# First V products from six 128 KB pieces, the identity loaded later, a warm-up on zeros

## The chip, the core and the metric

The kernel runs on one core of one Trainium2 chip. The metric is the device time of one execution in microseconds (us); lower is better. The engines are named as the profile names them: PE (TensorE matmul; PEld is its weight load), DVE (VectorE), ACT (ScalarE), POOL (GpSimd) and SP (SyncE, which issues all DMAs here).

## What is computed

One gated cross-attention layer with a feed-forward layer behind it, for 8 sequences of 128 rows and a model width of 512, in float32:

```python
x = x + tanh(g_xattn) * attention(layernorm(x), ctx, ctx, mask, wq, wk, wv, wo)   # 32 query heads, 8 key/value heads, 128 wide, rotary
x = x + tanh(g_ffn) * swiglu(layernorm(x), W_gate, W_up, W_down)                  # hidden width 1376
```

Inside the attention, queries come from the normalised x, keys and values from the context `ctx` (8 x 128 x 512), keys and queries are rotated, and the softmax runs under a mask that is all ones in this case's data.

## The kernel before

Every large product is made in three passes: each operand is split into a rounded high part (`_hi`, a copy on ACT into float32r) and a low rest (`_lo`, a subtraction on DVE or POOL), and PE adds hi*hi, hi*lo and lo*hi (`product`, lines 468 to 470). So nothing can be multiplied until it was loaded by SP, copied by ACT and subtracted by DVE or POOL. The order of the work is written out by hand, one list for each engine; the engines meet at semaphores.

At the start the lists are, with `c(b)` for the context of sequence b, `v(0,m)` for half m of the value weights of the first pair of heads, `k`, `q` for key and query weights, `x(b)` for the rows of sequence b:

- SP issues, in this order, the identity `idn` (64 KB), c(0), v(0,0), v(0,1), c(1) to c(3), k, x(0) to x(3), c(4) to c(7), the rotary tables, the four q, x(4) to x(7), the mask, and more weights. Each of the named blocks but the identity (64 KB) and the mask (512 KB) has 256 KB. None of these first loads waits for anything.
- PE waits for the identity, makes 8 products of it with itself (`keep_clock`, `WARM = 8`; two matmul records each), then `project_v(0, 0)` to `(0, 3)`, the first rotary unit `project_rope((0, 0, 0))` (keys, from k and c(0) to c(3)), `project_v(0, 4)` and `(0, 5)`, the transposes of the normalised rows 0 and 1 (`first_transpose_x`, line 487), `project_v(0, 6)`, `(0, 7)`, the transposes 2 and 3, `project_rope((0, 1, 0))`, and then the query units. A `project_v` has 12 matmuls of 256 columns, a `project_rope` 12 of 512. Each `project_v` waits for its context's low part and for both halves of the value weights.
- ACT splits (high part) c(0), v(0,0), v(0,1), c(1), c(2), c(3), k, then copies V of sequences 0 and 1 out of PSUM (`take_v`, line 859), then c(4), V 2, c(5), V 3, c(6), c(7), then writes the normalised rows 0 and 1 (`first_row`, line 801), swaps halves for the first rotary unit (lines 852, 853), and so on.
- DVE makes the low parts of c(0), v(0,0), v(0,1), c(2), k, then V low parts and row statistics (`ln_stat`, line 1084) in turn, `ln_moments`, `ln_add_eps`, then c(5), V 3, and the first rotation (line 1150).
- POOL makes the low parts of c(1), c(3), c(4), then the first layer-norm scale (`ln_scale`, lines 1415 and 1418, which `first_row` waits for), then c(6) and c(7).

Weights pass through a ring of 7 slots (`raw`); block n waits for the low part of block n - 7. After this start the kernel runs 64 units of attention and 11 chunks of the feed-forward layer, in which the PE list is the longest.

Of the kernel before, what the change touches and what calls it, by code (L numbers as in the profile page):

```python
# [5 lines left out]
P = 128  # L6
# [3 lines left out]
ACT = mybir.ActivationFunctionType  # L10
# [4 lines left out]
WARM = 8  # L15
RING = 7
# [8 lines left out]
def gated_cross_attention_block(  # L25
# [104 lines left out]
    dve_blocks = [("v", 0, 0), ("v", 0, 1), ("k", 0, 0)] + [("o", 0, h) for h in range(HPG)]  # L130
    pool_blocks = [blk for blk in blocks if blk not in dve_blocks]

    with ExitStack() as ctx:
# [115 lines left out]
        ident_in, tables_in, mask_in, gates_in = sem("ident_in"), sem("tables_in"), sem("mask_in"), sem("gates_in")  # L249
        x_in = [sem(f"x_in{b}") for b in range(B)]  # L250
# [35 lines left out]
        C_DVE = (0, 2, 5)  # L286
        C_POOL = tuple(b for b in range(B) if b not in C_DVE)

# [7 lines left out]
        def c_raw(b):  # L296
            return q_rot[:, b // HALF, b % HALF, :]

# [51 lines left out]

        def weight_split(blk):

            if blk in dve_blocks:
                return w_lo_dve_ok, dve_blocks.index(blk) + 1
            return w_lo_ok, pool_blocks.index(blk) + 1
# [4 lines left out]
        def _(sp):  # L360
            def load_c(b):
                sp.dma_start(c_raw(b), ctx_t[b].rearrange("p k r -> p (k r)")).then_inc(c_in[b], 16)
# [43 lines left out]

            sp.dma_start(idn[:, :], ident).then_inc(ident_in, 16)
            load_c(0)
            load_w(("v", 0, 0))
            load_w(("v", 0, 1))  # L410
            for b in range(1, HALF):
                load_c(b)
            load_w(("k", 0, 0))
            for b in range(HALF):
                load_x(b)
# [49 lines left out]
        def _(pe):  # L465
# [15 lines left out]
            def keep_clock(products):  # L481
                for _ in range(products):
                    pe.matmul(bank[3][:, 0:P], idn[:, :], idn[:, :], start=True, stop=True)
# [22 lines left out]
            def project_v(pair, b):  # L506
                n = pair * B + b
                if pair == 0:
                    context_ready(b)
                    weights_ready(("v", 0, 1))  # L510
                    if b >= 4:
                        pe.wait_ge(v_lo_ok, b - 3)
                    ps = ps_v_first[b % 4]
                else:
                    weights_ready(("v", pair, 1))
                    pe.wait_ge(v_lo_ok, n)
                    ps = ps_v
                for k in range(KC):
                    mm = product(ps[:, 0:2 * P], (part(c_hi, b)[:, k, :], part(c_lo, b)[:, k, :]),
                                 (wv_hi[:, k, :], wv_lo[:, k, :]), k == 0, k == KC - 1)  # L520
# [142 lines left out]
            pe.wait_ge(ident_in, 16)  # L663
# [5 lines left out]
            project_v(0, 5)  # L669
            first_transpose_x(0)  # L670
# [79 lines left out]
        def _(act):  # L750
# [3 lines left out]

            def split_w(blk):
                n = block_no[blk]
                kind, i, m = blk
                act.wait_ge(w_in[n % RING], 16 * (n // RING + 1))
# [128 lines left out]
            split_c(0)  # L887
            split_w(("v", 0, 0))
            split_w(("v", 0, 1))
# [176 lines left out]
        def _(dve):  # L1066
# [3 lines left out]
            def split_c(b):  # L1070
                dve.wait_ge(c_hi_ok, b + 1)
                sub(part(c_lo, b), chunks(c_raw(b)), part(c_hi, b)).then_inc(c_lo_dve_ok, 1)

            def split_w(blk):
                n = block_no[blk]
                dve.wait_ge(w_hi_ok, n + 1)
# [51 lines left out]
            def weight_sums(f, which):  # L1128
                up, gate = block_no[("up", f, 0)], block_no[("gate", f, 0)]
                dve.wait_ge(w_in[up % RING], 16 * (up // RING + 1))  # L1130
                dve.wait_ge(w_in[gate % RING], 16 * (gate // RING + 1))
# [64 lines left out]

            split_c(0)
            split_w(("v", 0, 0))
            split_w(("v", 0, 1))
            split_c(2)  # L1200
# [197 lines left out]
        def _(pool):  # L1398
# [3 lines left out]
            def split_c(b):  # L1402
                pool.wait_ge(c_hi_ok, b + 1)
                sub(part(c_lo, b), chunks(c_raw(b)), part(c_hi, b)).then_inc(c_lo_ok, 1)

            def split_w(blk):
                n = block_no[blk]
                pool.wait_ge(w_hi_ok, n + 1)
# [51 lines left out]
            split_c(1)  # L1460
            split_c(3)
# [117 lines left out]
```

## Time and profile before

| | us |
|---|---|
| median of 3 runs (lowest, highest) | 736.61 (735.49, 737.22) |
| the profiled execution: its own time | 737.46 |
| the profiled execution: span from the first to the last instruction | 735.6 |
| busy in it: PE, PEld, DVE, ACT, POOL | 721.2, 610.5, 470.9, 485.9, 385.7 |

The profiled execution is one run with the hardware profiler on. Its span leaves out 1.86 us of the execution around the instructions. A row of the timeline has start, duration, engine, line, operation, what it writes and reads, and, in brackets, how long the engine had been idle before it and what ended that. A row of several instructions has their count behind an x, and its duration runs from the start of the first to the end of the last.

### The profile page before, as it was taken

The numbers are of one execution on the slowest core, as the hardware profiler recorded it, in microseconds if no ns is written. First come the engines' busy times: TensorE is split into PE (matmuls) and PEld (weight loads), VectorE is DVE, ScalarE is ACT, GpSimd is POOL, SyncE is SP. The second block draws the span as 40 slices with busy tenths as digits, with TensorE's granted clock in tenths as the row PEclk, the third lists the DMA queues.
The fourth block names the chain that finished last, engine by engine and source line by source line (L and its number), as shares of the span: only waits on it lengthen the run. The fifth ranks groups of instructions, "written<-read, shape, count | busy, mean of one in ns | idle before, by whom it ended". The sixth has DMA issues, their size and how long they took to land. (4 is left out here: it accounts for less than half of the span.)

```text
span 735.6 us, 11440 instructions
## 1 busy us (share of the span) xinstructions
PE 721.2 (98%) x3622; PEld 610.5 (83%) x3622; DVE 470.9 (64%) x832; ACT 485.9 (66%) x1327; POOL 385.7 (52%) x330
## 2 busy tenths in 40 slices
PE   7999999999999999999999999999998999999998
PEld 7977888888888888888888888888776788888876
DVE  5777666656576665556566565567687976768731
ACT  5889887767687775767787576767877654433331
POOL 3747565444465552546565354534587645445343
PEclk9999999999999999999999999999999999999999
DMA  8413433323333313333332323123553133222231
GB/s 311 150 30 115 145 126 99 92 91 97 100 119 116 112 59 99 106 97 116 124 105 89 111 88 115 49 68 95 164 170 117 33 96 101 72 87 58 72 129 58
DMA packets 69995, 76.85 MB, mean 104 GB/s; under 512 B 7856, under 2 KB 41264, under 8 KB 69936
## 3 DMA queue, kind: packets, MB, share of 16 engines
q1 hardware_dynamic: 69936, 76.12, 32.8%
q8 instruction: 30, 0.49, 0.3%
q14 instruction: 29, 0.24, 0.1%
HBM read 57.21 MB, written 18.87 MB: 103 GB/s over the span
## 5 line engine op out<-in xcount | busy, mean ns | idle before, releaser
L1436 POOL TENSOR_TENSOR q_rot<-rope_c,rope_s 128x512 f32<-128x512 f32 x64 | 82.8, 1294 | 172.1 <-DVE rope_s L1155 172.1
L1150 DVE TENSOR_TENSOR rope_c<-bank,tables 128x512 f32<-128x512 f32 x80 | 55.3, 691 | 150.3 <-ACT swap L853 150.3
L852 ACT ACTIVATE swap<-bank 64x512 f32<-64x512 f32 x80 | 47.7, 596 | 111.1 <-PE bank L470 110.8
L468 PE MATMUL bank<-xn_hi,wq_hi 128*128 128x512 f32 x256 | 102.4, 400 | 0.0
L468 PE MATMUL bank<-wo_hi,ot_hi 128*128 128x512 f32 x256 | 100.0, 391 | 1.2 <-issue 1.2
L469 PE MATMUL bank<-xn_lo,wq_hi 128*128 128x512 f32 x256 | 100.0, 391 | 0.0
L470 PE MATMUL bank<-xn_hi,wq_lo 128*128 128x512 f32 x256 | 99.8, 390 | 0.0
L469 PE MATMUL bank<-wo_lo,ot_hi 128*128 128x512 f32 x256 | 99.7, 390 | 0.0
L470 PE MATMUL bank<-wo_hi,ot_lo 128*128 128x512 f32 x256 | 99.7, 389 | 0.0
L866 ACT ACTIVATE prob<-bank,nmax 128x128 f32<-128x128 f32 x256 | 89.9, 368 | 2.3 <-DVE nmax L1174 2.2
L874 ACT ACTIVATE prob<-prob,rinv 128x128 f32<-128x128 f32 x240 | 77.0, 394 | 12.8 <-DVE rinv L1178 12.8
L1400 POOL TENSOR_TENSOR pt_lo<-pt_raw,pt_hi 128x512 fp32r<-128x512 f32 x60 | 77.5, 1291 | 5.3 <-ACT pt_hi L881 5.3
L547 PEld LDWEIGHTS bank<-k_rot,q_rot 128*128 128x128 f32 x512 | 66.6, 191 | 4.8
L547 PE MATMUL bank<-k_rot,q_rot 128*128 128x128 f32 x512 | 67.0, 274 | 0.0
L468 PEld LDWEIGHTS bank<-wo_hi,ot_hi 128*128 128x128 f32 x256 | 48.1, 188 | 12.5 <-issue 2.6
L1400 POOL TENSOR_TENSOR wv_lo<-raw,wv_hi 128x512 fp32r<-128x512 f32 x28 | 36.2, 1292 | 41.5 <-ACT wv_hi L791 41.5
L1155 DVE TENSOR_TENSOR rope_s<-swap,tables 128x512 f32<-128x512 f32 x80 | 57.3, 716 | 0.0
L470 PEld LDWEIGHTS bank<-xn_hi,wq_lo 128*128 128x128 f32 x256 | 48.1, 188 | 10.2
L470 PEld LDWEIGHTS bank<-wo_hi,ot_lo 128*128 128x128 f32 x256 | 48.1, 188 | 10.0
L469 PEld LDWEIGHTS bank<-wo_lo,ot_hi 128*128 128x128 f32 x256 | 48.1, 188 | 9.8
L468 PEld LDWEIGHTS bank<-xn_hi,wq_hi 128*128 128x128 f32 x256 | 48.3, 189 | 9.2 <-DVE rope_c L1150 0.7
L469 PEld LDWEIGHTS bank<-xn_lo,wq_hi 128*128 128x128 f32 x256 | 48.3, 189 | 8.3
(199 smaller groups left out, 1800.5 us busy)
## 6 DMA issues: line engine op xcount, KB each, us to landing
p_scratch<-turned SPq DMA_DIRECT2D x64, 256.0 KB, 2.0
pt_raw<-p_scratch SPq DMA_DIRECT2D x256, 64.0 KB, 2.0
raw<-in_w_ffn SPq DMA_DIRECT2D x55, 256.0 KB, 2.7
raw<-in_wq SPq DMA_DIRECT2D x32, 256.0 KB, 2.9
raw<-in_wo SPq DMA_DIRECT2D x32, 256.0 KB, 3.0
q_rot<-in_ctx_t SPq DMA_DIRECT2D x8, 256.0 KB, 5.8
raw<-in_wv SPq DMA_DIRECT2D x8, 256.0 KB, 2.7
raw<-in_wk SPq DMA_DIRECT2D x8, 256.0 KB, 2.8
```

The lines of the kernel that those rows point to most:

```text
L468: pe.matmul(out_ps, lh, rh, start=first, stop=False)
L469: pe.matmul(out_ps, lh, rl, start=False, stop=False)
L470: return pe.matmul(out_ps, ll, rh, start=False, stop=last)
L547: mm = pe.matmul(ps_s[u % 2][:, h * P:(h + 1) * P], q_rot[:, half, h, r], k_rot[:, half, r], start=True, stop=True)
L852: act.activation(swap[0:P // 2, n % 2, :], ps[P // 2:P, :], ACT.Copy)
L866: e = act.activation(prob[:, u % 2, h, :], ps_s[u % 2][:, h * P:(h + 1) * P], ACT.Exp, bias=nmax[:, u % 4, h:h + 1], scale=-1.0, accum_out ...
L874: e = act.activation(p1, p1, ACT.Copy, scale=rinv[:, u % 4, h:h + 1])
L1150: dve.tensor_tensor(heads(rope_c[:, n % 2, :]), heads(ps_rope[n % 2][:, :]), over_heads(cos_k if unit[2] == 0 else cos_q), ALU.mult).then_ ...
L1155: dve.tensor_tensor(heads(rope_s[:, n % 2, :]), heads(swap[:, n % 2, :]), over_heads(sin_k if unit[2] == 0 else sin_q), ALU.mult).then_inc ...
L1400: return pool.tensor_tensor(out_lo, whole, f32(hi), ALU.subtract)
L1436: pool.tensor_tensor(rotated(unit), rope_c[:, n % 2, :], rope_s[:, n % 2, :], ALU.add).then_inc(rot_ok, 1)
```

## The change

- The first context block c(0) and the two halves of the value weights are loaded as six DMAs of 128 KB in the order of `PIECES`: w0, c(0) chunks 0 and 1, w1, c(0) chunks 2 and 3, w2, w3. Each has a semaphore of its own, is copied by ACT and subtracted by DVE by itself, and the four inner steps of `project_v(0, 0)` wait for 2, 3, 5 and 6 finished pieces in turn.
- The identity is loaded behind k; PE waits for it ahead of the first transposes.
- The warm-up multiplies zeros, which DVE writes into a part of `rope_c` as its first instruction (`silence`), and has 9 products for 8.
- DVE makes the low parts of c(1), c(3) and c(5) (c(0), c(2), c(5) before), POOL those of c(2), c(4), c(6), c(7).
- The counts that other engines wait for are shifted to match.

```diff
--- before.py
+++ after.py
@@ -12,7 +12,7 @@
 LN_EPS = 1e-5
 MASKED = -1e9
 NO_BOUND = 3e38
-WARM = 8
+WARM = 9
 RING = 7
 AHEAD = 5
 BLK = 32
@@ -127,8 +127,8 @@
     blocks += last_weights
     block_no = {blk: n for n, blk in enumerate(blocks)}
     assert len(block_no) == len(blocks)
-    dve_blocks = [("v", 0, 0), ("v", 0, 1), ("k", 0, 0)] + [("o", 0, h) for h in range(HPG)]
-    pool_blocks = [blk for blk in blocks if blk not in dve_blocks]
+    dve_blocks = [("k", 0, 0)] + [("o", 0, h) for h in range(HPG)]
+    pool_blocks = [blk for blk in blocks if blk not in dve_blocks and blk[:2] != ("v", 0)]
 
     with ExitStack() as ctx:
         def sb(name, shape, dt=F32):
@@ -247,6 +247,8 @@
         hid_late, u4 = swap[:, 1, :], q_rot[:, 1, 3, :]
 
         ident_in, tables_in, mask_in, gates_in = sem("ident_in"), sem("tables_in"), sem("mask_in"), sem("gates_in")
+        silence_ok, piece_hi_ok, piece_lo_ok = sem("silence_ok"), sem("piece_hi_ok"), sem("piece_lo_ok")
+        piece_in = [sem(f"piece_in{n}") for n in range(6)]
         x_in = [sem(f"x_in{b}") for b in range(B)]
         c_in = [sem(f"c_in{b}") for b in range(B)]
         w_in = [sem(f"w_in{n}") for n in range(RING)]
@@ -283,8 +285,12 @@
             sem(n) for n in ("hid_hi_ok", "hid_lo_ok", "late_hi_ok", "late_lo_ok"))
         dn_done, y_done, y_ok = sem("dn_done"), sem("y_done"), sem("y_ok")
 
-        C_DVE = (0, 2, 5)
-        C_POOL = tuple(b for b in range(B) if b not in C_DVE)
+        C_DVE = (1, 3, 5)
+        C_POOL = tuple(b for b in range(1, B) if b not in C_DVE)
+
+        PIECES = (("w", 0), ("c", 0), ("w", 1), ("c", 1), ("w", 2), ("w", 3))
+
+        silence = rope_c[:, 0, 0:P]
 
         def f32(ap):
             return ap.bitcast(F32)
@@ -295,6 +301,15 @@
 
         def c_raw(b):
             return q_rot[:, b // HALF, b % HALF, :]
+
+        def piece(n):
+
+            kind, k = PIECES[n]
+            if kind == "w":
+                c = slice(k % 2 * 2 * P, (k % 2 + 1) * 2 * P)
+                return raw[:, k // 2, c], wv_hi[:, k, :], wv_lo[:, k, :]
+            c = slice(2 * k, 2 * k + 2)
+            return chunks(c_raw(0))[:, c, :], part(c_hi, 0)[:, c, :], part(c_lo, 0)[:, c, :]
 
         def chunks(ap):
             return ap.rearrange("p (k r) -> p k r", k=KC)
@@ -348,8 +363,14 @@
             at = SIDE + f % 2 * SIDE_COLS + n * HB
             return slice(at, at + HB)
 
+        def arrived(n):
+
+            return w_in[n % RING], 16 * (n // RING + (n % RING > 1))
+
         def weight_split(blk):
 
+            if blk[:2] == ("v", 0):
+                return piece_lo_ok, 3 * (blk[2] + 1)
             if blk in dve_blocks:
                 return w_lo_dve_ok, dve_blocks.index(blk) + 1
             return w_lo_ok, pool_blocks.index(blk) + 1
@@ -358,6 +379,11 @@
 
         @block.sync
         def _(sp):
+            def load_piece(n):
+                kind, k = PIECES[n]
+                of = wv[0, k // 2][:, k % 2 * 2 * P:(k % 2 + 1) * 2 * P] if kind == "w" else ctx_t[0][:, 2 * k:2 * k + 2, :]
+                sp.dma_start(piece(n)[0], of).then_inc(piece_in[n], 16)
+
             def load_c(b):
                 sp.dma_start(c_raw(b), ctx_t[b].rearrange("p k r -> p (k r)")).then_inc(c_in[b], 16)
 
@@ -404,13 +430,12 @@
                 sp.wait_ge(y_ok, b + 1)
                 sp.dma_start(out[b], acc[:, b, :]).then_inc(out_stored, 16)
 
-            sp.dma_start(idn[:, :], ident).then_inc(ident_in, 16)
-            load_c(0)
-            load_w(("v", 0, 0))
-            load_w(("v", 0, 1))
+            for n in range(len(PIECES)):
+                load_piece(n)
             for b in range(1, HALF):
                 load_c(b)
             load_w(("k", 0, 0))
+            sp.dma_start(idn[:, :], ident).then_inc(ident_in, 16)
             for b in range(HALF):
                 load_x(b)
             for b in range(HALF, B):
@@ -480,7 +505,7 @@
 
             def keep_clock(products):
                 for _ in range(products):
-                    pe.matmul(bank[3][:, 0:P], idn[:, :], idn[:, :], start=True, stop=True)
+                    pe.matmul(bank[3][:, 0:P], silence, silence, start=True, stop=True)
 
             def transpose_x(b, rows, ps):
                 for k in range(KC):
@@ -506,8 +531,9 @@
             def project_v(pair, b):
                 n = pair * B + b
                 if pair == 0:
-                    context_ready(b)
-                    weights_ready(("v", 0, 1))
+                    if b >= 1:
+                        context_ready(b)
+                        weights_ready(("v", 0, 1))
                     if b >= 4:
                         pe.wait_ge(v_lo_ok, b - 3)
                     ps = ps_v_first[b % 4]
@@ -516,6 +542,8 @@
                     pe.wait_ge(v_lo_ok, n)
                     ps = ps_v
                 for k in range(KC):
+                    if n == 0:
+                        pe.wait_ge(piece_lo_ok, (2, 3, 5, 6)[k])
                     mm = product(ps[:, 0:2 * P], (part(c_hi, b)[:, k, :], part(c_lo, b)[:, k, :]),
                                  (wv_hi[:, k, :], wv_lo[:, k, :]), k == 0, k == KC - 1)
                 mm.then_inc(v_done, 1)
@@ -660,13 +688,14 @@
                 if f < FC - 1:
                     mm.then_inc(dn_done, 1)
 
-            pe.wait_ge(ident_in, 16)
+            pe.wait_ge(silence_ok, 1)
             keep_clock(WARM)
             for b in range(4):
                 project_v(0, b)
             project_rope((0, 0, 0))
             project_v(0, 4)
             project_v(0, 5)
+            pe.wait_ge(ident_in, 16)
             first_transpose_x(0)
             first_transpose_x(1)
             project_v(0, 6)
@@ -752,10 +781,15 @@
                 act.wait_ge(c_in[b], 16)
                 act.activation(part(c_hi, b), chunks(c_raw(b)), ACT.Copy).then_inc(c_hi_ok, 1)
 
+            def split_piece(n):
+                whole, hi, _ = piece(n)
+                act.wait_ge(piece_in[n], 16)
+                act.activation(hi, whole, ACT.Copy).then_inc(piece_hi_ok, 1)
+
             def split_w(blk):
                 n = block_no[blk]
                 kind, i, m = blk
-                act.wait_ge(w_in[n % RING], 16 * (n // RING + 1))
+                act.wait_ge(*arrived(n))
                 if kind == "v" and i >= 1:
                     act.wait_ge(v_done, i * B)
                 elif kind == "k" and i >= 1:
@@ -884,9 +918,8 @@
                 act.wait_ge(o_done, u + 1)
                 act.activation(by_quarter(ot_hi[:, u % 2, :]), quarters(ps_o[:, :]), ACT.Copy).then_inc(ot_hi_ok, 1)
 
-            split_c(0)
-            split_w(("v", 0, 0))
-            split_w(("v", 0, 1))
+            for n in range(len(PIECES)):
+                split_piece(n)
             split_c(1)
             split_c(2)
             split_c(3)
@@ -1068,12 +1101,17 @@
                 return dve.tensor_tensor(out_lo, whole, f32(hi), ALU.subtract)
 
             def split_c(b):
-                dve.wait_ge(c_hi_ok, b + 1)
+                dve.wait_ge(c_hi_ok, b)
                 sub(part(c_lo, b), chunks(c_raw(b)), part(c_hi, b)).then_inc(c_lo_dve_ok, 1)
+
+            def split_piece(n):
+                whole, hi, lo = piece(n)
+                dve.wait_ge(piece_hi_ok, n + 1)
+                sub(lo, whole, hi).then_inc(piece_lo_ok, 1)
 
             def split_w(blk):
                 n = block_no[blk]
-                dve.wait_ge(w_hi_ok, n + 1)
+                dve.wait_ge(w_hi_ok, n - 1)
                 sub(weight(blk, False), raw[:, n % RING, :], weight(blk, True)).then_inc(w_lo_dve_ok, 1)
 
             def ln_stat(b, total):
@@ -1127,8 +1165,8 @@
 
             def weight_sums(f, which):
                 up, gate = block_no[("up", f, 0)], block_no[("gate", f, 0)]
-                dve.wait_ge(w_in[up % RING], 16 * (up // RING + 1))
-                dve.wait_ge(w_in[gate % RING], 16 * (gate // RING + 1))
+                dve.wait_ge(*arrived(up))
+                dve.wait_ge(*arrived(gate))
                 if f >= 1:
                     dve.wait_ge(*weight_split(("gate", f - 1, 0)))
                 u, g = raw[:, up % RING, :], raw[:, gate % RING, :]
@@ -1194,10 +1232,11 @@
                 dve.scalar_tensor_tensor(out=acc[:, b, :], in0=ps_wo[:, :], scalar=gate_tanh[:, 0:1],
                                          in1=acc[:, b, :], op0=ALU.mult, op1=ALU.add).then_inc(acc_ok, 1)
 
-            split_c(0)
-            split_w(("v", 0, 0))
-            split_w(("v", 0, 1))
-            split_c(2)
+            dve.memset(silence, 0.0).then_inc(silence_ok, 1)
+            for n in range(len(PIECES)):
+                split_piece(n)
+            split_c(1)
+            split_c(3)
             split_w(("k", 0, 0))
             split_v(0, 0)
             ln_stat(0, 0)
@@ -1400,12 +1439,12 @@
                 return pool.tensor_tensor(out_lo, whole, f32(hi), ALU.subtract)
 
             def split_c(b):
-                pool.wait_ge(c_hi_ok, b + 1)
+                pool.wait_ge(c_hi_ok, b)
                 sub(part(c_lo, b), chunks(c_raw(b)), part(c_hi, b)).then_inc(c_lo_ok, 1)
 
             def split_w(blk):
                 n = block_no[blk]
-                pool.wait_ge(w_hi_ok, n + 1)
+                pool.wait_ge(w_hi_ok, n - 1)
                 src = {"up": raw[:, n % RING, HB:DM], "gate": s_sums}.get(blk[0], raw[:, n % RING, :])
                 sub(weight(blk, False), src, weight(blk, True)).then_inc(w_lo_ok, 1)
 
@@ -1457,8 +1496,7 @@
 
             pool.memset(minus_half[:, :], -0.5).then_inc(half_ok, 1)
             pool.wait_ge(half_ok, 1)
-            split_c(1)
-            split_c(3)
+            split_c(2)
             split_c(4)
             ln_scale(0, HALF, 1)
             split_c(6)
```

## Rows read from the trace of the kernel before

**Rows 1.** The timeline of the SP queue, first loads (start, time to issue).

```profile
0.72 0.39 SPq L407 DMA_DIRECT2D idn<-in_ident  x1
1.17 0.42 SPq L362 DMA_DIRECT2D q_rot<-in_ctx_t  x1
1.64 0.90 SPq L383 DMA_DIRECT2D raw<-in_wv  x2
2.58 1.38 SPq L362 DMA_DIRECT2D q_rot<-in_ctx_t  x3
...
6.73 2.32 SPq L362 DMA_DIRECT2D q_rot<-in_ctx_t  x4
```

**Rows 2.** The DMA view of three short stretches: KB each, us from issue to landing.

```profile
q_rot<-in_ctx_t SPq DMA_DIRECT2D x1, 256.0 KB, 2.8
idn<-in_ident SPq DMA_DIRECT2D x1, 64.0 KB, 1.8
...
raw<-in_wv SPq DMA_DIRECT2D x1, 256.0 KB, 4.8
q_rot<-in_ctx_t SPq DMA_DIRECT2D x1, 256.0 KB, 5.0
...
q_rot<-in_ctx_t SPq DMA_DIRECT2D x1, 256.0 KB, 6.2
```

**Rows 3.** The timeline of PE: warm-up, first products, first rotary unit, transposes 2 and 3.

```profile
2.57 3.78 PE L483 MATMUL bank<-idn 128*128 128x128 f32 x16 [2.57 <-DMA idn<-in_ident]
8.44 0.55 PE L468 MATMUL bank<-wv_hi,c_hi 128*128 128x256 f32 x1 [2.08 <-DVE wv_lo L1068]
...
11.56 0.35 PE L470 MATMUL bank<-wv_hi,c_lo 128*128 128x256 f32 x1
11.76 0.28 PE L468 MATMUL bank<-wv_hi,c_hi 128*128 128x256 f32 x1
...
15.70 0.40 PE L468 MATMUL bank<-c_hi,wk_hi 128*128 128x512 f32 x1
...
25.07 1.04 PE L487 MATMUL bank<-idn,prob 128*128 128x128 f32 x8
```

**Rows 4.** The timeline of ACT: V copies, context splits and normalised rows.

```profile
13.30 0.62 ACT L753 ACTIVATE c_hi<-q_rot 128x512 fp32r<-128x512 f32 x1
14.46 0.38 ACT L859 ACTIVATE v_hi<-bank 128x256 fp32r<-128x256 f32 x1 [0.54 <-PE bank L470]
...
18.32 1.52 ACT L801 ACTIVATE prob<-acc,shift,rstd 128x512 f32<-128x512 f32 x2 [0.99 <-POOL shift L1418]
...
23.11 1.53 ACT L801 ACTIVATE prob<-acc,shift,rstd 128x512 f32<-128x512 f32 x2
```

**Rows 5.** The timeline of DVE: low parts, the fourth row's statistics, a rotation.

```profile
4.63 0.69 DVE L1068 TENSOR_TENSOR c_lo<-q_rot,c_hi 128x512 fp32r<-128x512 f32 x1 [4.63 <-ACT c_hi L753]
...
8.88 1.30 DVE L1068 TENSOR_TENSOR c_lo<-q_rot,c_hi 128x512 fp32r<-128x512 f32 x1 [0.59 <-ACT c_hi L753]
...
15.30 0.68 DVE L1084 BATCH_NORM_STATS2 stats<-acc 128x6 f32<-128x512 f32 x1
...
30.48 0.68 DVE L1150 TENSOR_TENSOR rope_c<-bank,tables 128x512 f32<-128x512 f32 x1
```

**Rows 6.** The timeline of POOL: low parts of context, layer-norm scale.

```profile
8.35 2.96 POOL L1400 TENSOR_TENSOR c_lo<-q_rot,c_hi 128x512 fp32r<-128x512 f32 x2 [7.53 <-ACT c_hi L753]
...
16.61 1.39 POOL L1415 TENSOR_TENSOR rstd<-vareps,minus_half 128x4 f32<-128x4 f32 x1 [1.32 <-DVE vareps L1093]
```

**Rows 7.** Busy time in two stretches (length; PE, PEld, DVE, ACT, POOL; clock, DMA).

```profile
18.32:24.64 6.32, 6.32 (x55) 6.28 (x54) 3.47 (x7) 6.26 (x12) 4.49 (x4) 1.00 0.86 315
8.44:15.70 7.26, 7.26 (x48) 7.26 (x49) 6.16 (x9) 3.86 (x8) 4.16 (x3) 1.00 1.07 383
```

**Rows 8.** The timeline of PE: the fourth rotary unit starts; transposes 6 and 7.

```profile
31.41 0.39 PE L468 MATMUL bank<-xn_hi,wq_hi 128*128 128x512 f32 x1
...
38.55 1.22 PE L487 MATMUL bank<-idn,prob 128*128 128x128 f32 x8 [0.65 <-DVE xn_lo L1068]
```

## The prediction

> **What bounds the kernel now.** I read the page first: by its busy times (the table above) PE works 721.2 of 735.6 us and the next engine, ACT, 485.9. So nearly every microsecond that PE starts sooner comes off the end, unless another engine takes it back. Then I read the first 40 us engine by engine, since the change touches nothing behind them.
>
> PE's timeline has two holes at the start [rows 3]. It waits 2.57 us for the identity, multiplies it for 3.78 us, and stands still for 2.08 us until the last half of the value weights is split. The first product starts at 8.44. From there to the transposes at 25.07 PE has no hole; a window over 8.44 to 15.70 shows it busy all 7.26 us, with the DMA engines full at 383 GB/s [rows 7]. What released PE at 8.44 is a load: the second wv block is issued near 2.1 and takes 4.8 us, to 6.9 [rows 1, 2]; ACT's 0.63 and DVE's 0.69 us follow.
>
> Of the clock, the view's column says 1.00 throughout, but the spacing of the products says otherwise [rows 3]: 14 intervals from 8.44 to 11.56 are 0.22 us each, and 33 from 11.76 to 15.70 are 0.119. That is the step from the 1.2 to the 2.4 GHz level near 11.7. Ahead of it PE had worked without a break since 8.44; the 3.78 us on the identity had not raised it, for there 16 records take 0.236 us each, and the products behind the hole are still slow.
>
> **The change part by part.**
>
> *Zeros for the identity.* PE no longer waits for a DMA but for a DVE memset of 128x128. No such memset is in the trace; a DVE pass over 128x512 takes 0.69 us [rows 5], so it lies between 0 and 0.69, and I take a quarter, 0.2. SP's first instruction runs at 0.72 [rows 1]; taking the same for DVE, PE starts near 0.95. Nine products are 18 records of 0.236 us: the zeros end near 5.2 instead of 6.35.
>
> *The pieces.* Issues are 0.46 us apart [rows 1], so six pieces go out from 0.72 to 3.0. A 64 KB load took 1.8 us to land, the first 256 KB load 2.8 [rows 2]; a straight line gives 2.1 for 128 KB. So they land near 2.8, 3.3, 3.7, 4.2, 4.7 and 5.1. That is the lower bound. The upper one is what the second wv block met, 6.9, with 64 KB less ahead of it: 6.8. ACT takes about 0.35 per piece (half of 0.62, or 0.38 as for 256 columns of V [rows 4]) and DVE about the same, so the last inner step of `project_v(0, 0)` may start at 5.9 to 7.6, and the first three run behind the zeros from 5.2 on. The product ends near 6.6 to 8.0; before, at 11.0 (12 x 0.22 behind 8.44). The extra work (six copies and subtractions for three, five more waits) falls on ACT and DVE while they waited for DMAs before 6.9; without that cover it would be some 0.4 us.
>
> *Next late: the other contexts.* c(1) landed at 2.58 + 5.0 = 7.6 [rows 1, 2]. It has 768 KB ahead of it now and had 832, so I leave it there. ACT 0.63 and DVE 0.69 make `project_v(0, 1)` start near 8.9. At the fast clock its 12 products take 1.43: 10.3. c(2) lands some 0.6 later and goes through POOL, 1.48 us as two took 2.96 [rows 6]: 10.3 too. `project_v(0, 2)` ends at 11.8, c(3) on DVE beside POOL (1.30 [rows 5]) is ready at 10.8, and `project_v(0, 3)` ends at 13.2. The rotary unit behind it began at 15.70 [rows 3]: **PE gains 2.5 us here** with the fast clock. Had the loads no queue at all (last piece at 5.1, c(1) 0.7 later), it would be 4.2.
>
> *Identity moved behind k, loads moved.* The identity lands with k near 9.7 and is needed at the first transposes, after 18. Cover: more than 8 us. Every load behind the pieces is issued about 0.8 us later, but at 8.44 to 15.70 the DMA engines are full, so the landing is set by bytes and not by issue; the bytes ahead of x(0) are the same. I cost it at 0, with 0.6 either way.
>
> *What doesn't move: c(4).* It is issued at 6.73 and lands 6.2 later, at 12.9 [rows 1, 2]. In ACT's list c(4) stands ahead of `take_v(0, 2)`. Before, ACT split c(4) at 13.30 and took V 2 at 14.46, when PE delivered it [rows 4]. Now PE delivers at 11.8, but ACT is held by c(4) until 12.9 + 0.6 = 13.5: only 1.0 us sooner. Everything that hangs on it goes 1.0 sooner: the fourth statistics on DVE (15.30), POOL's power (16.61), the shift, ACT's first normalised row (18.32 to 17.3) [rows 4 to 6]. From 18.32 to the end of rows 2 and 3 at 24.64 [rows 4] ACT is busy 6.26 of 6.32 us [rows 7]: a fixed chain, now ending near 23.6. PE's transpose 3 needs its last row; it began half a group behind 25.07, at 25.6 [rows 3]. Now it can begin at 23.7. **So PE keeps 1.9 of its 2.5 us.** By the bounds of c(4)'s landing (0.6 earlier or later) this is 1.3 to 2.5.
>
> *Behind that.* The same ACT chain, 1.0 sooner, feeds the layer norm and the rotation of 30.48 on DVE; the fourth rotary unit on PE follows it at 31.41, 0.25 behind its end [rows 5, 8]. So PE may be held there to some 1.3. But at 38.55 PE waited 0.65 us for a low part [rows 8], whose chain runs through ACT from PE's third rotary unit, and that one is 1.9 ahead; PE then waits less. I take the loss as given back: 0, at most 0.6. The later kernel follows PE and shifts whole.
>
> **Sum.** 1.9 us (1.3 to 2.5) off the profiled execution's own 737.46: 735.6. That execution is 0.85 above the median. If its excess lies in the start, which the change evens out, the median gains 1.05; if elsewhere, 1.9. No row says which; I take 1.7, nearer to the second, because the other 700 us have more room for such an excess: **736.6 - 1.7 = 734.9**.
>
> A rule against the change: the Trainium skill, DMA: Bandwidth & Descriptors, Rules for kernel authors, tells to coalesce small transfers, and its bandwidth table has 138 GB/s at 64 KB and 341 at 1 MB. By 138 GB/s the pieces would end near 8 and the gain fall to about 0.5, an estimate from that page. The trace has both sides: slow first loads [rows 2] and 383 GB/s in 256 KB loads later [rows 7]; rival 1 prices it from the rows.
>
> **The rivals.** A difference below 0.2% (1.5 us) is about what a measurement of this kernel cannot tell from no change.
>
> 1. *Pieces are slow and push the stream.* Between the first two loads 192 KB more took 1.0 us longer [rows 2], 197 GB/s; at that rate 768 KB take 4.0 us, and c(1) to c(4) come 0.5 to 1.4 later. Each us of c(4) costs one of the 1.9: 0.5 to 1.4 gained, 735.2 to 736.1. Against it: from 8.44 on the same queue moved 383 GB/s [rows 7], and the straight line of 2.1 us per piece has room for the issue's 0.46. Chance 0.15.
> 2. *Hidden anyway.* ACT's c(4) and the normalised rows hold the start, and the timed runs of before were mostly less held than the profiled one (735.49 exists): 0 to 0.7, near 736.3. For it: the excess of 0.85. Chance 0.17.
> 3. *Loads meet no queue.* If the pieces land by 5.1 and c(4) a microsecond sooner, PE's 4.2 is cut to 2.9 by the rows: 733.7. Chance 0.13.
> 4. *The clock rises late: the slower side.* PE now has zeros to 5.2, products with waits between pieces, and gaps near 7 and 8.5. If the level stays at 1.2 GHz, a project_v costs 2.6 instead of 1.43 us; each us at that level costs 0.46. With a rise at 11.7 as before PE gains 1.3 (735.3). A rise at 14.5 brings it to nothing, and behind 17.8 the kernel is slower by over 1.5 (738 or more). For it: 3.78 us of work and a hole did not raise it. Against: PE's unbroken work from 0.95 to 5.9 is longer than the 3.3 us that preceded the rise before. The Trainium skill, TensorE: Matmul & The Clock Gate, part 1, says that the number of slow products varies from run to run and that one shouldn't fit to a count; no run shown here tests that. Chance 0.07 for slower, and 0.08 for a rise near 11.7, at 735.3.
>
> **How the numbers follow.** The forecast, a gain held by c(4) near 1.7, has 0.40. Faster by over 0.2%: seven tenths of the forecast (0.28), rival 3 (0.13) and some of the slow pieces and of the late rise (0.09) make 0.50. Slower by over 0.2%: rival 4's share of 0.07. The rest, 0.43, is the same. The range reaches from rival 3 (733.6) to the hidden case (736.6); the slower case and some of the edges stay outside.
>
> **What would show it.** The first PE row near 1.0 with 18 records; the first product near 5.2; pieces landing 2.1 us behind issue (slow: over 3); spacing 0.119 at `project_v(0, 1)` (rival 4: 0.22); c(4) splitting near 12.9 with `take_v(0, 2)` right behind; `first_row` near 17.3; transposes 2 and 3 near 23; the wait of 0.65 shorter. I am wrong if c(4) lands a microsecond off, if PE stands still ahead of `project_v(0, 1)` beyond 9.5, or if the clock is low there.

## The result, and the profile after

| | before | after |
|---|---|---|
| median (lowest, highest), us, 20 runs each | 736.60 (735.49, 737.65) | 737.71 (736.28, 739.27) |
| ratio, 95% interval | | 1.0017 [1.0011, 1.0023] |
| median span | 734.9 (35 runs beside the experiments) | 735.3 |
| median of the time around the span (time less span) | 1.87 | 2.58 |
| profiled execution: span | 735.6 | 735.5 |

The forecast was 1.7 us less; the kernel became 1.1 us slower. The third and fourth rows split the loss: 0.4 in the span and 0.7 around it. The 0.4 is unsure by itself (the span of before is of other executions); what the pieces cost is read from the experiments.

The timeline of TensorE after, excerpts: zeros, first products, the two waits, the first rotary unit, transposes 2 and 3, the fourth rotary unit, transposes 6 and 7.

```profile
1.04 4.21 PE L508 MATMUL bank<-rope_c 128*128 128x128 f32 x18 [1.04 <-DVE rope_c L1235]
4.90 0.56 PE L493 MATMUL bank<-wv_hi,c_hi 128*128 128x256 f32 x1
...
6.96 0.30 PE L495 MATMUL bank<-wv_hi,c_lo 128*128 128x256 f32 x1
7.11 0.28 PE L493 MATMUL bank<-wv_hi,c_hi 128*128 128x256 f32 x1
...
8.89 0.39 PE L493 MATMUL bank<-wv_hi,c_hi 128*128 128x256 f32 x1 [1.27 <-DVE c_lo L1101]
...
11.24 0.39 PE L493 MATMUL bank<-wv_hi,c_hi 128*128 128x256 f32 x1 [0.66 <-POOL c_lo L1439]
...
14.22 0.40 PE L493 MATMUL bank<-c_hi,wk_hi 128*128 128x512 f32 x1
...
23.90 1.35 PE L512 MATMUL bank<-idn,prob 128*128 128x128 f32 x8 [0.15 <-ACT prob L835]
...
31.01 0.50 PE L493 MATMUL bank<-xn_hi,wq_hi 128*128 128x512 f32 x1 [0.27 <-DVE rope_c L1188]
...
38.35 1.23 PE L512 MATMUL bank<-idn,prob 128*128 128x128 f32 x8 [0.72 <-DVE xn_lo L1101]
```

Against [rows 3, 8] the gain shrinks as one reads on: the first product is 3.5 us sooner, the first rotary unit 1.5 (14.22 for 15.70), transposes 2 and 3 1.2, the fourth rotary unit 0.4 and transposes 6 and 7 0.2. What was won is given back at the waits that the rows from 8.89 on have in brackets. (A bracket counts from the modelled end of the matmul before it, so the loss is somewhat more; the last wait was 0.65 before.)

The timeline of SP after:

```profile
0.72 0.39 SPq L385 DMA_DIRECT2D raw<-in_wv  x1
...
2.58 0.91 SPq L385 DMA_DIRECT2D raw<-in_wv  x2
3.52 1.38 SPq L388 DMA_DIRECT2D q_rot<-in_ctx_t  x3
...
8.10 1.99 SPq L388 DMA_DIRECT2D q_rot<-in_ctx_t  x4
```

Six issues take SP to 3.5, so c(1) is issued 0.94 later than in [rows 1] and c(4) 1.37 later. The DMA view of the short stretch around that issue of c(4) (x(3) falls into it too):

```profile
q_rot<-in_ctx_t SPq DMA_DIRECT2D x1, 256.0 KB, 5.8
```

c(4) lands at 8.10 + 5.8 = 13.9, a microsecond later than before (12.9 by [rows 1, 2]). The timelines of ScalarE and then of VectorE after show what that holds:

```profile
13.91 0.63 ACT L782 ACTIVATE c_hi<-q_rot 128x512 fp32r<-128x512 f32 x1 [2.36 <-DMA q_rot<-in_ctx_t]
14.45 0.37 ACT L893 ACTIVATE v_hi<-bank 128x256 fp32r<-128x256 f32 x1
...
18.21 1.52 ACT L835 ACTIVATE prob<-acc,shift,rstd 128x512 f32<-128x512 f32 x2 [1.56 <-POOL shift L1457]
```

```profile
10.44 1.30 DVE L1101 TENSOR_TENSOR c_lo<-q_rot,c_hi 128x512 fp32r<-128x512 f32 x1 [1.60 <-ACT c_hi L782]
...
13.52 1.27 DVE L1122 BATCH_NORM_STATS2 stats<-acc 128x6 f32<-128x512 f32 x2
14.85 0.42 DVE L1101 TENSOR_TENSOR v_lo<-bank,v_hi 128x256 fp32r<-128x256 f32 x1
15.19 0.68 DVE L1122 BATCH_NORM_STATS2 stats<-acc 128x6 f32<-128x512 f32 x1
```

ScalarE stands 2.36 us for c(4), takes V 2 at 14.45, as before (14.46, [rows 4]), and writes the first normalised row at 18.21 for 18.32. VectorE reaches the same point at the same time by a second chain: from the low part of c(3) at 10.44, also a late load, it works on to 14.8. Two chains end together in this execution, and both begin with loads.

The windows view over 3.0 to 9.0 us, of before, then after (columns as in [rows 7]; the last is GB/s):

```profile
3.00:4.50 1.50, 1.50 (x9) 1.50 (x9) 0.00 (x0) 0.53 (x1) 0.00 (x0) 1.00 1.14 373
4.50:6.00 1.50, 1.50 (x9) 1.50 (x8) 1.36 (x2) 0.73 (x2) 0.00 (x0) 1.00 0.85 268
6.00:7.50 1.50, 0.36 (x2) 0.06 (x1) 0.00 (x0) 0.56 (x1) 0.00 (x0) 1.00 0.86 302
7.50:9.00 1.50, 0.56 (x2) 0.59 (x3) 0.81 (x2) 1.43 (x4) 0.65 (x1) 1.00 0.97 365
```

```profile
3.00:4.50 1.50, 1.50 (x9) 1.50 (x9) 1.00 (x3) 1.35 (x4) 0.00 (x0) 1.00 0.78 253
4.50:6.00 1.50, 1.50 (x9) 1.50 (x9) 0.82 (x3) 0.86 (x3) 0.00 (x0) 1.00 0.99 288
6.00:7.50 1.50, 1.50 (x9) 1.28 (x8) 0.66 (x2) 0.23 (x2) 0.00 (x0) 1.00 1.00 292
7.50:9.00 1.50, 0.23 (x3) 0.12 (x2) 0.69 (x1) 0.61 (x1) 0.00 (x0) 1.00 0.97 284
```

While the pieces go out the DMA engines are 0.78 busy for 1.14. 128 KB in 0.47 us, the distance of two issues, is at most 280 GB/s. Over the four stretches the mean is 279 for 327 GB/s, though from 4.5 on the engines are busy 0.97 to 1.00. By 9.0 us 1.97 MB had been moved for 2.12.

**One sum to read all profiles by.** Before, the first normalised row starts at 18.32 and the span is 735.6: 717.3 behind it. After: 18.21 and 735.5, again 717.3. In the profiles of this study the difference stays at 717.1 to 717.5 (e12: 16.16 and 733.3; e14: 15.16 and 732.4), except for e2_zeros_alone (719.5), which lost 2 us more behind transposes 6 and 7. Transposes 6 and 7 start 20.1 to 20.4 us behind that row in all sixteen profiles, each time after a wait of 0.6 to 0.7. So in these profiles the start of that row sets the end; what TensorE gains beyond it is given back by transposes 6 and 7.

### The profile page after: what moved, and what is told of

The parts are those of the page before. It is cut to its first block and busy times, and to the rows that moved or that the text cites. A ratio compares the mean times of both kernels' runs of the same rounds, so it can differ in the third digit from the quotient of the medians.

```text
span 735.5 us, 11454 instructions
## 1 busy us (share of the span) xinstructions
PE 722.2 (98%) x3624; PEld 610.1 (83%) x3624; DVE 471.0 (64%) x837; ACT 486.5 (66%) x1330; POOL 384.5 (52%) x329
## 5 line engine op out<-in xcount | busy, mean ns | idle before, releaser
L908 ACT ACTIVATE prob<-prob,rinv 128x128 f32<-128x128 f32 x240 | 77.0, 394 | 12.9 <-DVE rinv L1216 12.8
L493 PEld LDWEIGHTS bank<-wo_hi,ot_hi 128*128 128x128 f32 x256 | 48.1, 188 | 12.6 <-issue 2.6
```

Source lines behind the costliest of these rows:

```text
L493: pe.matmul(out_ps, lh, rh, start=first, stop=False)
L908: e = act.activation(p1, p1, ACT.Copy, scale=rinv[:, u % 4, h:h + 1])
```

## The experiments

All are compared with the kernel before on the same chip. "Around" is the median time around the span, with the executions over 2.3 us; c(4) is where it landed and "row" where the first normalised row started, both in the profiled execution. Each diff is an excerpt of the run's edit; the remarks behind # are not in the code.

| run | median us | ratio, 95% | span | around (over 2.3) | c(4) | row |
|---|---|---|---|---|---|---|
| e1_before_again | 736.57 | 0.9996 [0.9987, 1.0005] | 734.7 | 1.87 (0 of 11) | 12.0 | 16.64 |
| e2_zeros_alone | 737.55 | 1.0009 [0.9997, 1.0020] | 734.7 | 2.50 (8 of 12) | 12.4 | 17.39 |
| e3_pieces_alone | 737.39 | 1.0007 [0.9998, 1.0016] | 735.6 | 1.81 (0 of 11) | 14.2 | 18.55 |
| e4_whole_loads | 736.66 | 0.9998 [0.9987, 1.0009] | 734.0 | 2.65 (7 of 12) | 12.4 | 16.73 |
| e5_rows_of_1k | 736.43 | 0.9998 [0.9986, 1.0010] | 734.25 | 2.65 (7 of 12) | 12.8 | 17.62 |
| e6_six_with_2k_rows | 738.48 | 1.0026 [1.0013, 1.0040] | 735.9 | 2.74 (8 of 12) | 14.1 | 18.43 |
| e7_before_nine | 736.64 | 0.9996 [0.9983, 1.0009] | 734.3 | 2.47 (7 of 12) | 12.5 | 18.14 |
| e8_zeros_identity_first | 737.32 | 1.0001 [0.9989, 1.0013] | 735.2 | 2.05 (0 of 12) | 12.4 | 18.39 |
| e9_eight_zeros | 737.08 | 1.0008 [0.9999, 1.0018] | 735.2 | 1.90 (0 of 11) | 13.6 | 17.96 |
| e10_two_queues | 736.50 | 0.9996 [0.9985, 1.0006] | 734.2 | 2.25 (6 of 12) | 12.5 | 16.80 |
| e11_c4_behind_v2 | 737.16 | 1.0004 [0.9993, 1.0014] | 734.8 | 2.29 (6 of 12) | 13.0 | 16.23 |
| e12_whole_eight_c4 | 735.23 | 0.9979 [0.9970, 0.9989] | 733.3 | 1.91 (0 of 11) | 12.3 | 16.16 |
| e13_transpose_twice | 737.71 | 1.0019 [1.0007, 1.0030] | 735.0 | 2.73 (12 of 12) | 12.6 | 17.62 |
| e14_c5_on_dve | 735.07 | 0.9979 [0.9968, 0.9989] | 733.2 | 1.90 (0 of 11) | 11.6 | 15.16 |

The kernel before itself had median spans of 734.9, 734.7, 734.9 and 734.7 in the four sets of runs, so differences of 0.2 in this column say nothing; the time around it was 1.82 to 1.93 in every execution. Three or four tenths are unsure too: the bare ninth product (e7) has 734.3. Only the profiled execution is known row by row, and it can be the best or the worst of its kernel.

The last two columns belong together. Where ScalarE waited for c(4) with V 2 behind it (the changed kernel, e3, e4, e6, e9, e10), the row follows c(4)'s landing by 4.3 us each time: 13.89 and 18.21, 14.23 and 18.55, 12.41 and 16.73, 14.10 and 18.43, 13.64 and 17.96, 12.47 and 16.80. In e1, with the lists of before, it is 4.6 us. In the first profile of before, e2, e5, e7, e8 and e13 TensorE delivered V 2 only after c(4) had been split, and the row follows ScalarE's copy of V 2 by 3.8 to 3.9 us. So with the first loads split whole the row hung on TensorE in every profile but e1's, and in the changed kernel it hangs on c(4).

**e1_before_again.** The kernel before, unchanged.

> The kernel before, unchanged, timed as if it were a change. Theory A (the loads behind the pieces land about 1 us later because of the change): c(4) is split near 13.3 and its last part lands near 12.9 again, the span lies near 735.6 and the time around the span near 1.9 us. Rival B (the late loads are chance; they differ from one execution to the next): c(4) lands anywhere from 12 to 14 here too. Rival C (time is lost around the span, not in it): the span is near 735.3 as in the changed kernel, and what lies around it is 1.9 us in nearly every execution, where the changed kernel has 2.6 to 2.9 in more than half of them.

Its profiled span is 733.9, that of the first profile 735.6, and 1.7 of the 1.7 lie ahead of the first row (16.64 and 18.32). So the 0.85 by which the first profiled execution was above the median lay in the start. The timeline of TensorE here shows what differs:

```profile
2.73 3.78 PE L483 MATMUL bank<-idn 128*128 128x128 f32 x16 [2.73 <-DMA idn<-in_ident]
7.03 0.36 PE L468 MATMUL bank<-wv_hi,c_hi 128*128 128x256 f32 x1 [0.52 <-DVE wv_lo L1068]
7.23 0.28 PE L469 MATMUL bank<-wv_lo,c_hi 128*128 128x256 f32 x1
7.34 0.28 PE L470 MATMUL bank<-wv_hi,c_lo 128*128 128x256 f32 x1
```

After a warm-up of the same length TensorE stood still for 0.52 us, not 2.08 [rows 3], so its first product is 1.4 us sooner. And the products are 0.12 apart from 7.23 on, the 2.4 GHz level, where [rows 3] has 0.22 up to 11.56: 14 intervals that are 0.10 longer make another 1.4. The records of the warm-up take 0.236 us each in both executions, so the forecast could not tell from them whether the level had risen. Then c(4), also sooner, was the last to come; ScalarE waited 1.22 us for it. So an early first product at the 2.4 GHz level, with which the forecast credits the change, comes in some executions of the kernel before too.

**e2_zeros_alone.** Before, with the zeros, nine products and the identity moved, the loads whole and awaited whole:

```diff
-WARM = 8
+WARM = 9
-            sp.dma_start(idn[:, :], ident).then_inc(ident_in, 16)   # first
+            sp.dma_start(idn[:, :], ident).then_inc(ident_in, 16)   # behind k
-                    pe.matmul(bank[3][:, 0:P], idn[:, :], idn[:, :], start=True, stop=True)
+                    pe.matmul(bank[3][:, 0:P], silence, silence, start=True, stop=True)
```

> Only the warm-up on zeros (9 products) and the later identity; contexts and weights are loaded and split whole as before. Theory A: the identity's 64 KB no longer stand ahead, the first product starts when the second wv half is split (7 to 8.5), c(4) lands near 12.8: within 0.5 us of the kernel before. Rival B: as the kernel before, 0 plus or minus 0.5. Rival C: if the memset, the extra semaphore or the later identity are what costs, it is slower by about 1 us already.

The span is that of before (734.7); the time around it is 2.50.

**e3_pieces_alone.** After, with the identity first and eight products of it, as before.

```diff
-WARM = 9
+WARM = 8
+            sp.dma_start(idn[:, :], ident).then_inc(ident_in, 16)   # ahead of the pieces
-                    pe.matmul(bank[3][:, 0:P], silence, silence, start=True, stop=True)
+                    pe.matmul(bank[3][:, 0:P], idn[:, :], idn[:, :], start=True, stop=True)
```

> Only the six pieces: the identity is loaded first and multiplied 8 times as before. Theory A: c(4) lands near 13.9 as in the changed kernel, first normalised row near 18.2, time 0.5 to 1.5 us over the kernel before. Rival B: no difference beyond 0.5 us, c(4) anywhere. Rival C: the time around the span is raised as in the changed kernel (eight more semaphores).

The span is 0.7 longer than before and the time around it not: the loss in the span belongs to the pieces, that around it to the other part. c(4) landed at 14.2.

**e4_whole_loads.** After, but three loads of 256 KB; the six splits stay.

```diff
-            for n in range(len(PIECES)):
-                load_piece(n)
+            sp.dma_start(raw[:, 0, :], wv[0, 0]).then_inc(piece_in[0], 16)
+            sp.dma_start(c_raw(0), ctx_t[0].rearrange("p k r -> p (k r)")).then_inc(piece_in[1], 16)
+            sp.dma_start(raw[:, 1, :], wv[0, 1]).then_inc(piece_in[4], 16)
```

> The changed kernel with c(0) and the two wv halves loaded as three DMAs of 256 KB, and still copied and subtracted in six pieces. Theory A: fewer and larger loads bring c(4) back to near 12.9; then the normalised rows start near 17.3 and the kernel is 1 us or more faster than the changed one, 0 to 1 faster than before. Rival B: as the changed kernel, plus or minus 0.5. Rival C: as the changed kernel, since nearly all the added semaphores are still there.

The span falls to 734.0. Rows of this kernel's windows view, same stretches:

```profile
3.00:4.50 1.50, 1.50 (x9) 1.50 (x9) 0.42 (x1) 0.42 (x1) 0.00 (x0) 1.00 0.90 285
4.50:6.00 1.50, 1.26 (x6) 0.96 (x6) 0.99 (x3) 1.44 (x5) 0.00 (x0) 1.00 0.96 329
6.00:7.50 1.50, 1.50 (x12) 1.31 (x10) 1.25 (x4) 0.95 (x3) 0.00 (x0) 1.00 1.00 340
7.50:9.00 1.50, 1.24 (x11) 1.22 (x11) 0.37 (x2) 1.28 (x3) 0.83 (x1) 1.00 1.05 375
```

Splitting in six costs nothing that shows; loading in six costs 1.3 us of span.

**e5_rows_of_1k.** Three DMAs again, two of them with rows of 1 KB, as the pieces have.

```diff
+            halves = wv[0].rearrange("m p r -> p m r")
+            sp.dma_start(raw[:, 0:2, 0:2 * P], halves[:, :, 0:2 * P]).then_inc(piece_in[0], 16)
+            sp.dma_start(c_raw(0), ctx_t[0].rearrange("p k r -> p (k r)")).then_inc(piece_in[1], 16)
+            sp.dma_start(raw[:, 0:2, 2 * P:4 * P], halves[:, :, 2 * P:4 * P]).then_inc(piece_in[2], 16)
```

> The changed kernel, with the first blocks in three DMAs of 256 KB, two of which move rows of 1 KB (the left and the right halves of both wv blocks), c(0) in rows of 2 KB. Row theory (the 1 KB rows are what delays the loads behind): c(4) lands at 13.5 or later, span near 735.3. Count theory (the number of DMAs is): c(4) near 12.4, span near 734.0, as with whole loads.

The span is 734.25. In the profile c(4) landed at 12.8; the row (17.62) follows V 2, which TensorE delivered only for 13.84, with a granted clock of 1.00 from 7 to 9 us and 0.54 from 9 to 11.

**e6_six_with_2k_rows.** Six DMAs again, each of 64 partitions with rows of 2 KB.

```diff
+                for half in range(2):
+                    rows = slice(half * P // 2, (half + 1) * P // 2)
+                    sp.dma_start(to[rows, :], of[rows, :]).then_inc(piece_in[2 * n + half], 16)
```

> The changed kernel, with the first blocks in six DMAs of 128 KB, each over 64 partitions in rows of 2 KB. Row theory: c(4) near 12.4, span near 734.0. Count theory: c(4) at 13.5 or later, span near 735.3. If 64 partitions are slow by themselves, the first blocks land later than 5.8 as well.

The short rows cost nothing that shows (734.25, beside 734.0); six DMAs with long rows cost 1.9 (735.9). In the timeline of SP e6's six take longer still to issue, 0.63 us each, and c(1) goes out at 4.53:

```profile
0.72 1.20 SPq L437 DMA_DIRECT2D raw<-in_wv  x2
1.98 1.23 SPq L437 DMA_DIRECT2D q_rot<-in_ctx_t  x2
3.25 1.24 SPq L437 DMA_DIRECT2D raw<-in_wv  x2
4.53 1.53 SPq L388 DMA_DIRECT2D q_rot<-in_ctx_t  x3
```

**e7_before_nine** and **e8_zeros_identity_first** take the other part apart: before with `WARM = 9` and nothing else; before with eight products of zeros, the identity still loaded first.

> The kernel before with 9 identity products for 8, nothing else. The time around the span is 1.87 us before, and 2.5 or more in most executions of every kernel with the zeros so far. If the length of PE's program is what does that, it is 2.5 or more here too and the kernel 0.6 us slower than before. If the zeros or the place of the identity do it, it stays at 1.9 and the kernel is within 0.3 us of before.

> The kernel before with the warm-up on zeros (8 products) while the identity is still the first load. If the early start of PE or the memset costs around the span, the time around it is 2.5 or more in most executions. If the later identity did, it is 1.9 here. Span: within 0.5 us of before (734.9), since the first product still waits for the second wv half.

The ninth product alone raises the time around the span to 2.46 to 2.94 in 7 of 12 executions; the other five have 1.85 to 1.92. Both groups have a median span of 734.3, with totals of 736.93 and 736.15: the time is added, not moved out of the span. The median of the whole is that of before all the same (736.64), since the span came out 0.4 lower. Zeros without the ninth product stay between 1.77 and 2.13.

**e9_eight_zeros.** After with `WARM = 8`.

> The changed kernel with 8 products of zeros for 9, so that PE's program is as long as before. If the program's length makes the time around the span, that is 1.9 us (2.6 in the changed kernel), the span stays near 735.3 and the time is near 737.1. If the early start of PE or the memset makes it, it stays at 2.6 and the time near 737.7.

The time around the span is 1.90 again, the span unchanged: the two losses are separate.

**e10_two_queues.** After; SP issues three of the pieces, ACT's queue the other three.

```diff
+            for n in range(1, len(PIECES), 2):
+                act.dma_start(piece(n)[0], of).then_inc(piece_in[n], 16)
```

> The changed kernel, with the six pieces issued by SP and ACT in turn, three each. Issue theory (six issues of 0.47 us each on one queue leave the DMA engines part empty and push every later load): c(4) lands near 12.4, as with three whole loads, and the span is near 734.0. Per-load theory (each of the six loads has a cost of its own on the DMA engines, whoever issues it): c(4) lands at 13.5 or later and the span stays near 735.3.

The timeline of ACT's queue, then of SP's:

```profile
0.72 0.89 ACTq L925 DMA_DIRECT2D q_rot<-in_ctx_t  x2
1.64 0.45 ACTq L925 DMA_DIRECT2D raw<-in_wv  x1
```

```profile
0.72 1.34 SPq L385 DMA_DIRECT2D raw<-in_wv  x3
2.10 1.38 SPq L388 DMA_DIRECT2D q_rot<-in_ctx_t  x3
```

The same six DMAs, c(1) issued at 2.10 instead of 3.52, and the span is 734.2. It is neither the pieces' size nor their number but their place on one queue, ahead of c(1) to c(4). By 9.0 us 2.19 MB had been moved here, 1.97 in the changed kernel and 2.33 in e4, although the stretch from 3.0 to 4.5 moved even less here (208 GB/s). Whether a second queue also moves bytes faster is not separated by this run, but e4 and e5 reach the same span with three issues on one queue. The Trainium skill, DMA: Bandwidth & Descriptors, Issuing engines are not separate DMA queues, says that issuing from several engines saves only the sequencer's time, usually small relative to the DMA. The trace agrees on what is saved; here, with 128 KB each, it was worth 1.1 us of span.

**e11_c4_behind_v2.** After; ACT takes V 2 ahead of c(4), VectorE makes the low part of c(4), GpSimd that of c(5).

```diff
-            split_c(4)          # ACT: now behind V 2
-        C_DVE = (1, 3, 5)
+        C_DVE = (1, 3, 4)
```

> The changed kernel with c(4) taken out of the way of the normalised rows: ACT takes V 2 ahead of c(4), DVE makes the low part of c(4), POOL that of c(5) behind the layer-norm scale. Chain theory (the landing of c(4) sets the first normalised row and through it the end): the first row starts near 16.7 for 18.2, and the span is 1.0 to 1.5 us below the changed kernel's 735.3. Rival (another wait takes its place at once, the landing of x(3) or POOL's list): the first row moves by less than 0.4 and the span by less than 0.3.

The first row started at 16.23 in the profiled execution, and over all executions the span fell by 0.5. In that profile c(4) was split at 12.97, a microsecond sooner than in the changed kernel's with the same six issues ahead of it, so only part of the row's 2.0 is the order's. VectorE's chain from c(3) is now the later one, and a new wait appears on TensorE, for c(5) behind GpSimd's layer-norm scale:

```profile
17.48 0.39 PE L493 MATMUL bank<-wv_hi,c_hi 128*128 128x256 f32 x1 [0.70 <-POOL c_lo L1439]
```

**e12_whole_eight_c4.** Whole loads (e4), eight products (e9) and the order of e11 together.

> Three whole loads split in six pieces, 8 products of zeros, c(4) behind V 2: what the runs so far point to, together. If the three parts add, the span is near 733.0 (734.0 with whole loads, 1 less by the order) and the time around it 1.9: 734.9, some 1.7 us faster than before. If the order only repeats what the whole loads gave, it is near 735.9.

735.23: faster than before by 0.21%, than the changed kernel by 0.34%. Span 733.3, around it 1.91.

**e13_transpose_twice.** Before with eight products; one transpose is made a second time.

```diff
+            pe.wait_ge(ln_rows, 1)
+            pe.transpose(ps_x_first[0][:, 0:P], rows_first[:, 0, 0:P], idn[:, :])
```

> The kernel before, with one of its transposes made a second time into the same place, late in TensorE's program, and nothing else changed: the eight warm-up products stay, and TensorE's program grows by a few records elsewhere. If the length of TensorE's program decides the time around the span, it is about 2.5 us in some half of the executions here too, and the median about 737.0 to 737.5 at a span of about 734.8. If the ninth warm-up product itself does it, the time around the span stays at 1.9 in all executions and the median at about 736.7.

The time around the span is 2.44 to 2.97 in all 12 executions, at a span as before. So it is not something that only the ninth product does. The first part of the page counts TensorE's instructions, here for before, this kernel, and after:

```profile
PE 721.2 (98%) x3622; PEld 610.5 (83%) x3622; DVE 470.9 (64%) x832; ACT 485.9 (66%) x1327; POOL 385.7 (52%) x330
```

```profile
PE 721.3 (98%) x3623; PEld 610.5 (83%) x3623; DVE 471.4 (64%) x832; ACT 486.4 (66%) x1327; POOL 386.2 (53%) x330
```

```profile
PE 722.2 (98%) x3624; PEld 610.1 (83%) x3624; DVE 471.0 (64%) x837; ACT 486.5 (66%) x1330; POOL 384.5 (52%) x329
```

Every kernel here with 3622 matmuls has 1.75 to 2.13 in all executions; those with 3623 or 3624 have 2.4 and more in half to all of them. The instructions of all engines together don't decide it: this kernel and e8 both have 11442, and e8 has no execution over 2.3.

**e14_c5_on_dve.** e12 with the low part of c(5) on VectorE, that of c(3) on GpSimd.

```diff
-        C_DVE = (1, 3, 4)
+        C_DVE = (1, 4, 5)
```

> The best kernel so far (pieces split from whole loads, eight zeros, the second V head split ahead of the fourth chunk), with the fifth chunk's low half made by VectorE instead of GpSimd, which takes the third. If TensorE's wait of 0.66 us for the fifth chunk's low half still counted, the span falls from 733.3 to about 732.7 and the time to about 734.6. If the wait behind it (the first rotary units) sets the time anyway, or GpSimd's third chunk makes a wait of its own, the time is 735.2 or up to 1 us more.

The wait for c(5) is gone, and the medians stay within 0.2 of e12 (735.07, 733.2): it no longer counted, since transposes 6 and 7 follow the first row. The profiled execution was the fastest of its eleven, and its row came at 15.16.

## Why the prediction was wrong

**Right.** The zeros start at 1.04 (0.95 said), the first product at 4.90 (5.2), the first four pieces land 2.2 us behind their issue as the lower bound had it (the last two 2.8, near 5.4 and 5.9 for 4.7 and 5.1), and the spacing falls to 0.12 us, the 2.4 GHz level, at 7.1, ahead of `project_v(0, 1)`. Rival 4 did not come. That c(4), V 2, the statistics, POOL's power and the first normalised row are the chain to watch was right as well: rival 2 had the place where the gain is hidden, but not its sign.

**Wrong: "the landing is set by bytes and not by issue … I cost it at 0, with 0.6 either way."** The 383 GB/s on which this stood are of 8.44 to 15.70, when the backlog was long. In the first 4 us there is none, and six issues of 128 KB feed at most 280 GB/s. c(4) was issued 1.37 later and landed 1.0 later in the profile, beyond the 0.6 either way. The experiments show that the number of issues on SP's queue ahead of it decides: median spans of 734.0, 734.25 and 734.2 with three (e4, e5, e10), of 735.2 to 735.9 with six (the changed kernel, e3, e6, e9; e11, in another order, has 734.8). That is the outcome of rival 1, "pieces are slow and push the stream", by another cause: not the size of a transfer but the time that its issue takes on SP's queue. c(2) was late by the same step: forecast to land 0.6 behind c(1), at 8.2, it was split at 9.13, TensorE stood 0.66 for its low part at 11.24, and "PE gains 2.5 us here" became 1.5.

**Wrong: "So PE keeps 1.9 of its 2.5 us", and "Behind that … 0, at most 0.6".** I gave TensorE more than the first normalised row gained. By the sum of 717.3 only the row's gain reaches the end. Even with c(4) unmoved it would have been 1.0, not 1.9; with c(4) late it is 0.1 in the profiled pair. The waits of 0.15, 0.27 and 0.72 at transposes 2 and 3, the fourth rotary unit and transposes 6 and 7 take back the rest; the last, which I thought would shrink, was 0.65 before.

**Wrong: the choice between 1.05 and 1.9 at the sum.** The profiled execution's excess over the median did lie in the start (e1): its first product, its rise to the 2.4 GHz level and its c(4) all came later than in another execution of the same kernel. Against the median span the change begins from 734.9, not 735.6.

**Missing: any term for the time around the span.** I carried 1.86 over unchanged. One or two matmul records more on TensorE add 0.6 to 0.9 to the median time around the span (e7, e13), and taking them away gives 0.7 back (e9): more than half of the measured loss. No row of the trace of before could have sized it; that the program grew could have been said.

**Open.** Why one or two more matmul records cost time outside the span, and why in only some executions; and why in the changed kernel the DMA engines, busy 0.97 to 1.00 from 4.5 to 9 us, still move only 284 to 292 GB/s, where those of e4 move 329 to 375. The size of the delay varies too: in e11's profile, with the same six issues, c(4) landed at 13.0.

## What to carry to other kernels

Before cutting a first load into pieces, count the issues on the queue ahead of the next thing that is late: split the work on a whole load first, which cost nothing that shows here, and put extra issues on another queue. When one engine gains at the start, follow the chain of the others to the next place where it waits; only what that chain gains is kept, and a fixed distance from one row to the end is a quick test for it. Take a profiled execution's span against the median span, and look at the time around it by itself.

## What was not expected of the hardware

- The time around the span changed with TensorE's program: 1.82 to 1.93 us in each of 105 executions beside the first twelve experiments at 3622 matmuls, 2.44 to 2.97 in all 12 at 3623, and at 3624 two groups, in e7 1.85 to 1.92 and 2.46 to 2.94.
- The 0.12 us spacing began at very different times. In the kernel before it was there from the first products in e1 and came at 11.8 in the first profile. The other four kernels that split the first loads whole reached it at 11.0 to 13.3, the ten that split them in six at 4.7 to 7.2. After the same 18 records on zeros from 1.04 on it began at 7.1 in the changed kernel and at 6.1 in e11. The Trainium skill, TensorE: Matmul & The Clock Gate, part 1, says that the number of slow products varies from run to run; the two executions of the kernel before, with 14 slow intervals and none, agree.
- A DMA of 64 partitions with rows of 2 KB took 0.63 us to issue, one of 128 partitions with rows of 1 KB 0.47.
